# Three fp32r passes instead of one fp32 product for the recurrent term of LSTM layer 3

**Trace summary.** One profiled execution on the slowest core, in us unless ns is written; L12 is line 12 of the kernel. 1 busy time (PEld: TensorE's weight loads), 2 busy tenths in 40 slices (PEclk: granted clock), 3 DMA queues, 4 the chain that ended last, 5 costly groups with the idle time before them and its releaser, 6 DMA issues.

```text
span 153.2 us, 2785 instructions; the slowest of 8 cores (151.5 to 153.2 us)
## 1 busy us (share of the span) xinstructions
PE 144.1 (94%) x872; PEld 117.1 (76%) x872; DVE 129.0 (84%) x441; ACT 117.5 (77%) x317; POOL 30.1 (20%) x54
## 2 busy tenths in 40 slices
PE   5979999999999999999999999999999999978991
PEld 2347665755869968989899989878999997867781
DVE  3559999999989697868699997488897998999893
ACT  3228979979985739985897768564969989999980
POOL 2246356033232953000000000000000031323000
PEclk9999999999999999999999999999999999999999
DMA  3778810000000000000000000000000000000125
GB/s 97 192 165 240 271 57 0 0 2 0 2 0 4 0 0 2 0 4 0 0 0 0 4 4 0 0 0 4 0 0 0 4 0 0 0 0 6 36 83 157
DMA packets 7183, 5.12 MB, mean 33 GB/s; under 512 B 768, under 2 KB 6144, under 8 KB 7168
## 3 DMA queue, kind: packets, MB, share of 16 engines
q1 hardware_dynamic: 7168, 4.94, 11.6%
HBM read 3.89 MB, written 1.05 MB: 32 GB/s over the span
## 4 chain that ended last, share of the span: by engine, by line
PE 66%; ACT 16%; DVE 14%; issue 2%; DVEq 0%; ACTq 0%
PE bank L1134 16%; PE bank L1128 9%; PE bank L1120 9%; PE bank L1122 8%; ACT h L868 6%; PE bank L1010 5%; PE bank L1087 3%; PE bank L1078 3%; PE bank L1095 2%; PE bank L1109 2%; ACT z L926 2%; PE bank L1114 2%; DVE u L731 2%; DVE st L569 2%; DVE u L724 2%
## 5 line engine op out<-in xcount | busy, mean ns | idle before, releaser
L926 ACT ACTIVATE z<-bank,gb 128x128 f32<-128x128 f32 (+3 forms) x102 | 42.6, 462 | 11.9 <-PE bank L1134 6.8
L1134 PE MATMUL bank<-e,WhhT 128*128 128x128 f32 (+2 forms) x160 | 29.9, 331 | 0.2 <-DVE e L796 0.2
L499 POOL TENSOR_TENSOR rs<-ve,half 128x4 f32<-128x4 f32 (+1 forms) x17 | 16.8, 991 | 49.0 <-DVE ve L580 49.0
L1134 PEld LDWEIGHTS bank<-e,WhhT 128*128 128x128 f32 x160 | 23.2, 191 | 3.5 <-DVE e L796 0.5
L1120 PE MATMUL bank<-hH,WihH 128*128 128x256 f32 (+2 forms) x72 | 22.2, 326 | 0.0
L868 ACT ACTIVATE h<-x,nb,rs 128x128 f32<-128x128 f32 x48 | 20.0, 487 | 1.8 <-POOL nb L503 1.7
L1122 PE MATMUL bank<-hH,WihL 128*128 128x256 f32 (+2 forms) x72 | 20.5, 300 | 0.0
L1128 PE MATMUL bank<-hL,WihH 128*128 128x256 f32 (+2 forms) x72 | 17.2, 302 | 0.0
L1120 PEld LDWEIGHTS bank<-hH,WihH 128*128 128x128 f32 x72 | 13.6, 189 | 0.7 <-ACT z L926 0.2
L1122 PEld LDWEIGHTS bank<-hH,WihL 128*128 128x128 f32 x72 | 13.6, 189 | 0.6
L1128 PEld LDWEIGHTS bank<-hL,WihH 128*128 128x128 f32 x72 | 11.6, 188 | 0.7 <-DVE hL L813 0.2
(11 more groups left out here) (147 smaller groups left out, 344.6 us busy)
## 6 DMA issues: line engine op xcount, KB each, us to landing
xin<-in_x SPq DMA_DIRECT2D x8, 128.0 KB, 5.4
WihT<-in_wih_t SPq DMA_DIRECT2D x1, 1024.0 KB, 12.4
out<-xin SPq DMA_DIRECT2D x8, 128.0 KB, 1.8
WhhT<-in_whh_t SPq DMA_DIRECT2D x1, 768.0 KB, 11.7
rows_bc<-in_rows SPq DMA_DIRECT2D x1, 320.0 KB, 7.2
mats<-in_sem_gcn_w SPq DMA_DIRECT2D x1, 320.0 KB, 9.9
graph_t<-in_graph SPq DMA_DIRECT2D x1, 256.0 KB, 4.6
attW<-in_att_w SPq DMA_DIRECT2D x1, 64.0 KB, 9.7
```

The source lines that it names most:

```text
L499: return g.tensor_tensor(rs[c][:, of], ve[c][:, 0, of], half[:, of], ALU.pow)
L926: return a(dst, src, ACT.Tanh, bias=gb[:, p - 1, which:which + 1], scale=(1.0 if which == G else 0.5) * (1.0 if p == 1 else 0.5))
L1134: ins = mm_(dst, weights[:, which * P:(which + 1) * P], x_, start=False, stop=True, skip_group_check=True)
```

**Old kernel.**

| | before |
|---|---|
| median of 3 runs | 154.44 us (154.35 to 154.46) |
| the profiled execution's own time | 154.94 us |
| its span on the slowest core | 153.2 us |
| span of the other cores | 151.5 to 152.6 us |
| PE busy | 144.1 us (94%), 872 matmul records |
| DVE busy | 129.0 us (84%), 441 instructions |
| ACT busy | 117.5 us (77%), 317 instructions |
| POOL busy | 30.1 us (20%), 54 instructions |

**Task.**

```python
def step(carry, x_t):
    h, c = carry
    g = x_t @ Wih.T + h @ Whh.T + bias
    i, f, gg, o = jnp.split(g, 4, axis=-1)
    c = sigmoid(f) * c + sigmoid(i) * jnp.tanh(gg)
    h = sigmoid(o) * jnp.tanh(c)
    return ((h, c), None)
...
for p in range(1, MAX_SKIP + 1):          # MAX_SKIP = 4, N = D = H = 128
    nw = Tv // p
    wins = h[:, :nw * p, :].reshape(Bv * nw, p, Hd)
    last = _lstm_last(Wih[p - 1], Whh[p - 1], bih[p - 1], bhh[p - 1], wins)
    h = h.at[:, jnp.arange(nw) * p + (p - 1), :].set(last.reshape(Bv, nw, Hd))
```

**Patch.** For layer 3 alone, each recurrent product becomes three fp32r passes: high weights by high state, low weights by high state, high weights by low state. The first two passes of all four gates come first (`rig`, `rfo`), then the third pass of all four (`lig`, `lfo`). ScalarE's gates i and g now wait for `lig`, f and o for `lfo`. VectorE writes `h` as fp32r (`h`), then once more in full (`hf`), and subtracts (`hl`). Two constants are added: the high part of `Whh` on ScalarE (`R3H`), the low part on GpSimd (`R3L`). The whole of `PLAN` is new; of it only layer 3's rows are shown.

```diff
+SPLIT = (3,)
...
             if s:
-                pe += [at + "rig", at + "rfo"]
+                pe += [at + "rig", at + "rfo"] + ([at + "lig", at + "lfo"] if p in SPLIT else [])
...
+        if p in SPLIT and not last:
+            dve += [at + "hf", at + "hl"]
...
-            "3.0xig": (82828, 90115), "3.0xfo": (85518, 91975), "3.1xig": (85983, 95642), "3.1xfo": (86913, 96572),
-            "3.1rig": (87843, 97502), "3.1rfo": (88979, 98638), "3.2xig": (91045, 99852), "3.2xfo": (92440, 101490),
-            "3.2rig": (93370, 103080), "3.2rfo": (94506, 104216),
+            "3.0xig": (82191, 89774), "3.0xfo": (85589, 91652), "3.1xig": (86054, 95096), "3.1xfo": (86984, 96026),
+            "3.1rig": (87914, 96956), "3.1rfo": (88534, 97576), "3.1lig": (89154, 98196), "3.1lfo": (89464, 98506),
+            "3.2xig": (90722, 99720), "3.2xfo": (92117, 102018), "3.2rig": (93236, 102948), "3.2rfo": (93856, 103568),
+            "3.2lig": (94476, 104188), "3.2lfo": (94786, 104498),
...
+                elif what == "hl":
+                    dve.wait_ge(*after(stage, "dve", c, at + "hf"))
+                    v.tensor_tensor(hsL[p][c][:, 0:n], h_[:, 0:n], hsH[p][c][:, 0:n], ALU.subtract).then_inc(done, 1)
-                elif what == "h":
+                elif what in ("h", "hf"):
                     dve.wait_ge(*after(stage, "act", c, at + "tc"))
                     a, b = to_[:, 0:n], tc_[:, 0:n]
                     if s < p - 1:
-                        dst = h_[:, 0:n]
+                        dst = (hsH[p][c] if p in SPLIT and what == "h" else h_)[:, 0:n]
...
+            def products_of(p, s):
+                return "x" if s == 0 else "l" if p in SPLIT else "r"
...
-                act.wait_ge(*after("pair", "pe", k, at + ("r" if s else "x") + ("ig" if which in (I, G) else "fo")))
+                act.wait_ge(*after("pair", "pe", k, at + products_of(p, s) + ("ig" if which in (I, G) else "fo")))
...
+            def split_recurrent_products(stage, what, places, p, s, c, n):
+                if what[0] == "r":
+                    pe.wait_ge(*after_const("pool", f"R{p}L"))
+                    return high_products(places, WhhH[p], WhhL[p], hsH[p][c][:, 0:n], ())
+                pe.wait_ge(*after(stage, "dve", c, f"{p}.{s - 1}hl"))
+                return low_products(places, WhhH[p], hsL[p][c][:, 0:n], True)
```

More of the change, by code:

```diff
@@ L73 @@
         "pe": ["warm1", "warm0", "colsum", "brs", "brsW"],
-        "act": ["fh0", "sWH", "Wg0H", "W2H", "W1H"],
+        "act": ["fh0", "sWH", "Wg0H", "W2H", "W1H", "R3H"],
         "dve": ["half", "warm", "identr", "fst", "fag", "fve", "ebH", "in0", "ebL", "colsum", "rsL", "in1", "a_in",
@@ L78 @@
         "pool": ["ones", "zero", "ident", "frs", "fnb", "dg", "sem0", "sem1", "sWL", "Wg0L", "W3L", "W1L", "W2L",
-                 "W4L"],
+                 "W4L", "R3L"],
     },
@@ L107 @@
         "const": {
-            "warm1": (1556,), "warm0": (5872,), "colsum": (8528,), "brs": (34000,), "brsW": (39302,),
+            "warm1": (1556,), "warm0": (5872,), "colsum": (8528,), "brs": (31417,), "brsW": (39748,),
         },
         "front": {
-            "outb": (8754, 12007, 16867, 17333), "inb": (9220, 12473, 18265, 17799),
-            "hT": (9725, 12939, 18731, 21874), "in": (10247, 13379, 19171, 22945),
-            "gates": (11111, 15107, 20114, 26574), "out": (14243, 16003, 21010, 32116),
[3 rows of a table removed]
+            "outb": (8754, 12040, 16451, 19551), "inb": (9220, 12506, 16917, 20017),
+            "hT": (9758, 12972, 18247, 21379), "in": (10280, 14691, 18687, 22330),
+            "gates": (11144, 15555, 20483, 26047), "out": (13827, 17383, 24658, 31519),
[3 rows of a table added]
         },
         "gcn": {
-            "q": (37348, 42706, 50465, 60031), "w0": (42007, 44954, 53330, 63395), "w1": (44050, 46703, 56825, 65156),
-            "w2": (47607, 49036, 59127, 67467),
+            "q": (38844, 42634, 52497, 60102), "w0": (41935, 45025, 54799, 63466), "w1": (44121, 46774, 56896, 65227),
+            "w2": (51593, 48728, 59198, 67538),
         },
         "lstm": {
[5 rows of a table removed]
[5 rows of a table added]
         },
         "pair": {
-            "3.0xig": (82828, 90115), "3.0xfo": (85518, 91975), "3.1xig": (85983, 95642), "3.1xfo": (86913, 96572),
-            "3.1rig": (87843, 97502), "3.1rfo": (88979, 98638), "3.2xig": (91045, 99852), "3.2xfo": (92440, 101490),
-            "3.2rig": (93370, 103080), "3.2rfo": (94506, 104216),
[4 rows of a table added]
         },
         "last": {
[5 rows of a table removed]
[5 rows of a table added]
         },
         "att": {
[5 rows of a table removed]
[5 rows of a table added]
         },
@@ L150 @@
         "const": {
-            "fh0": (808,), "sWH": (19861,), "Wg0H": (20275,), "W2H": (34689,), "W1H": (37930,),
+            "fh0": (800,), "sWH": (19722,), "Wg0H": (21741,), "W2H": (38901,), "W1H": (44810,), "R3H": (51868,),
         },
         "front": {
[6 rows of a table removed]
[6 rows of a table added]
         },
         "gcn": {
-            "qH": (38451, 43809, 51568, 61840), "hin": (52057, 50174, 60259, 68570),
+            "qH": (39947, 43737, 53600, 61364), "hin": (52696, 49831, 60306, 68890),
         },
         "lstm": {
[7 rows of a table removed]
[7 rows of a table added]
         },
         "pair": {
[4 rows of a table removed]
[4 rows of a table added]
         },
         "last": {
[10 rows of a table removed]
[10 rows of a table added]
         },
         "att": {
[5 rows of a table removed]
[5 rows of a table added]
         },
@@ L200 @@
         "const": {
[L201 to L206, removed]
+            "half": (875,), "warm": (876,), "identr": (1613,), "fst": (3334,), "fag": (3831,), "fve": (5199,),
+            "ebH": (6380,), "in0": (6586,), "ebL": (6870,), "colsum": (8953,), "rsL": (9324,), "in1": (9525,),
+            "a_in": (9849,), "out0": (12787,), "out1": (13072,), "a_out": (13396,), "dr": (18635,), "biasH": (18825,),
+            "biasL": (19085,), "W3H": (25402,), "bgH": (27532,), "bgL": (28487,), "nbrs": (32109,), "y1c": (40286,),
+            "gb": (51718,), "gbO": (51926,), "gbIF": (52010,), "W4H": (52088,), "w1": (65037,), "w2": (65235,),
+            "maskr": (104902,), "w2r": (105236,), "w1r": (105426,),
         },
         "front": {
[8 rows of a table removed]
[8 rows of a table added]
         },
         "gcn": {
-            "qL": (40350, 44439, 52499, 63044), "y0": (42975, 45929, 55594, 64363),
-            "y1": (46686, 47874, 57996, 66327), "hinL": (53096, 50804, 61015, 69200),
+            "qL": (40577, 44675, 54502, 61994), "y0": (42903, 45993, 55767, 64434),
+            "y1": (46758, 47945, 58067, 66398), "hinL": (53898, 50461, 61063, 69520),
         },
         "lstm": {
[6 rows of a table removed]
[6 rows of a table added]
         },
         "pair": {
-            "3.0c": (84951, 93023), "3.0h": (87120, 95643), "3.1ig": (90485, 100405), "3.1fc": (90905, 100825),
-            "3.1c": (91446, 101366), "3.1h": (92603, 102424), "3.2ig": (96075, 105409), "3.2fc": (96496, 106124),
-            "3.2c": (97037, 106665), "3.2h": (98095, 107815),
[4 rows of a table added]
         },
         "last": {
[8 rows of a table removed]
[8 rows of a table added]
         },
         "att": {
[6 rows of a table removed]
[6 rows of a table added]
         },
@@ L255 @@
         "const": {
-            "ones": (803,), "zero": (942,), "ident": (1289,), "frs": (4403,), "fnb": (5205,), "dg": (10162,),
-            "sem0": (10565,), "sem1": (10807,), "sWL": (20720,), "Wg0L": (21685,), "W3L": (48156,), "W1L": (49389,),
-            "W2L": (50753,), "W4L": (51986,),
+            "ones": (802,), "zero": (941,), "ident": (1288,), "frs": (5524,), "fnb": (6326,), "dg": (6476,),
+            "sem0": (6879,), "sem1": (7303,), "sWL": (20321,), "Wg0L": (35470,), "W3L": (41837,), "W1L": (45511,),
+            "W2L": (48228,), "W4L": (52586,), "R3L": (53819,),
         },
         "front": {
[3 rows of a table removed]
[3 rows of a table added]
         },
         "att": {
-            "wh1": (132019, 116642, 123411, 128080), "rs3": (135918, 122166, 127120, 130780),
-            "nb3": (137007, 123255, 128209, 131869),
+            "wh1": (132007, 116380, 122954, 128347), "rs3": (135906, 121680, 127108, 130768),
+            "nb3": (136995, 122804, 128197, 131857),
         },
@@ L324, in graph_layers_kernel @@
         WhhT = sb("WhhT", [MAX_SKIP - 1, 4 * P])
+        WhhH = {p: sb(f"WhhH_{p}", [4 * P], F32R) for p in SPLIT}
+        WhhL = {p: sb(f"WhhL_{p}", [4 * P], F32R) for p in SPLIT}
         lb = sb("lb", [2, MAX_SKIP, 4])
@@ L404, in graph_layers_kernel @@
         tf2, hs2 = flat_of(e1)[0::2], flat_of(e1)[1::2]
+        hsH = {p: [sb(f"hsH{p}_{c}", [(CHAINS if p == 2 else 2 * CHAINS) * (P // p)], F32R) for c in range(CHAINS // max(1, p - 1))]
+               for p in SPLIT}
```

(26 more changed lines are left out.)

**Predicted.** The prediction took PE to set the pace, with DVE nearly as full. It summed -1.6 us of PE work and +1.5 us of waits to about nothing: 154.3 us, range 153.3 to 155.3 us.

**After the run.** About level: a run takes 0.39% more time than it did.

The changed kernel took 154.84 us (median of 12 runs, 154.45 to 157.34) and the kernel before, timed beside it, 154.45 us. The ratio is 1.0039, with a 95% interval of 1.0025 to 1.0054: slower by 0.4%, about 0.6 us by the ratio. Ratios are taken over the executions in which no core ran at a lower clock, medians over all, so a ratio here is not exactly the quotient of the two medians beside it.

What follows compares the result with a forecast made beforehand.

Steps and rivals of the forecast that it cites:

- the closing balance: Whole kernel: 1.6 us less PE work against 1.5 us more waits, about nothing, so 154.3 us.
- the reordered earlier stages: Stages ahead of layer 3, newly ordered in the plan: may give or take some tenths of a us.
- The two holes that had been read from the plan: PE waits: after the last pair's `lfo` of step 1 (98.8 to 99.7 us), and 0.6 us before layer 4's first products.
- a wrong frame: Between 84 and 96 us PE, busy 6.00 of 6.00 us, sets the pace; its saved work is weighed against waits.
- the second hole: PE's wait before the first products of layer 4, put at 0.6 us.
- The removed work: Layer 3's recurrent steps: fp32 gates at 2.26 us become 12 passes at 1.86, 0.40 us less a step, 1.6 in all.
- The delay of gate i: Layer 3's recurrent steps: i and g wait for ten passes, 1.55 us instead of 1.13, so ScalarE starts 0.42 us later.
- ScalarE's four readings: Each layer 3 recurrent step: four activations follow the later start, 0.42 us apart or more, 0.53 us each.
- The vector engine's work: Layer 3: four `hf` of about 0.5 us and four subtractions at 0.7, 4.8 us more on a nearly full engine.
- the strongest way to a slower kernel: DVE's 4.8 us delay layer 4's `h` and input splits; the hole before layer 4 grows 1 us, ending at 155.3 us.

**Why the prediction was wrong.**

**The outcome and its main cause.** The kernel became 0.4% slower, ratio 1.0039 (1.0025 to 1.0054), though its matmul work fell by 1.69 us. The main cause: the split held up the recurrence of the second pair of chains through matmul, ScalarE and VectorE in two ways, and PE waited 2.09 us more. First, the high passes of all four gates come ahead, so gates i and g are complete only after ten passes. ScalarE reads gate i 1.74 us after a step's first pass, where it had been 1.33 us after the first fp32 product, and in step 2 gate o 3.83 us after it, where it had been 3.67. Second, the vector engine has eight more operations, and the last four passes wait for their result, the low part of the state. Over the pair's two recurrent steps the recurrence took 11.65 us instead of 11.07. Each of the two by itself is enough to use up the gain. From the first transpose to the vector engine's last record the kernel before took 142.19 us and the changed kernel 142.69. Without the second (the low passes read the high state, and the result lacks the low part) it took 142.66, without the first (the low passes of i and g moved ahead, six passes) 142.52, without both 141.11. This last kernel has all twelve passes in place; reading starts at 1.13 us, the recurrence takes 10.51 us, and it took 153.65 us beside 154.28 (ratio 0.9947). With plain fp32 products and only the reading of i and g put back behind all four products, the kernel took 157.88 us beside 154.28 (ratio 1.0231), so a late reading costs time without any split.

**The step that failed** was the closing balance, "-1.6 from PE, +1.5 from waits, about nothing", with "the reordered earlier stages may give or take some tenths" left at zero. The work was right, but the waits came to +2.09 us. In the new order with the old fp32 products they were 10.86 us, against 10.60 before, so 0.26 us came with the order (0.28 of waits ahead of layer 3) and 1.83 us with the split (12.69). The two holes that had been read from the plan were there, 0.92 and 0.46 us against the 0.9 and 0.6 foreseen. Missing were 0.34 us of smaller waits in layer 3, 0.1 us behind it, and the order. By the whole stretch the new order alone made 0.24 of the 0.50 us (142.19 to 142.69), with each kernel profiled once.

**Behind it stood a wrong frame.** The prediction took PE as what sets the pace, since it was busy 6.00 of 6.00 us, and set its saved work against holes in it. But PE, the wait for gates i and g, and the vector engine with the low part of the state were limits at nearly the same height. In the kernel before, the chain of waits between 90 and 108 us is PE's alone; in the changed kernel 12.1 us of it are the vector engine's, on every core; without the vector engine's extra operations 17.0 us are PE's again. When the second hole was removed by leaving those operations out, the kernel took 142.66 us where the changed kernel takes 142.69: 0.44 us turned up as other waits in layer 4. Holes are not terms that add.

**The removed work was right.** Predicted 0.40 us a step and 1.6 in all, measured 0.42 and 1.69. The Trainium skill, "FP8 and Floating Point Precision", section "TensorE Precision Notes", counts four passes through the array for a true fp32 product; the trace comes near it, with 0.565 us for one gate in fp32 and 0.153 us for one fp32r pass, 3.7 times as much.

**The delay of gate i was right.** Predicted 0.42 us, measured 0.41. That ScalarE's four readings follow 0.42 us apart or more was right too (0.42 to 0.44 us in step 1), and is why f and o gained nothing from PE's earlier end: in step 2 gate f was read 2.61 us after the first pass, before 2.46.

**The vector engine's work was mis-sized, and it was one of two limits.** It was given 4.8 us (a subtraction at 0.7 us) and named as the strongest way to a slower kernel. A subtraction took 0.50 us and all eight operations 4.0. A kernel without them took 155.57 us beside 155.09 (1.003, interval 0.997 to 1.009), on the trace 0.03 us less than the changed kernel, so they alone did not make the kernel slower. But in the changed kernel four of them, 1.88 us, lie on the chain of waits. Once gates i and g could be read after six passes, leaving the eight out was worth 1.41 us (142.52 to 141.11). Whether that is the vector engine's time or PE's wait for the low part is not separated, since both went at once.

**The same hole without a split.** The next step's input products of i and g write into the banks that ScalarE reads. In fp32, 1.13 us of products of f and o covered that reading of 0.97 us for the two gates; in the changed kernel 0.31 us of low passes do. The difference, 0.66 us, and the start of a matmul behind it are the 0.75 us that PE stands. The Trainium skill, "Perfetto Trace Analysis", section "Matmuls", advises to rotate independent matmul groups through different PSUM banks, so that ScalarE's or VectorE's evacuation of one overlaps the next group's matmuls. The trace agrees with that advice: with most of the cover gone, PE was idle for 0.75 us.

**The old order would not have saved it.** The split put into the order of before took 157.58 us beside 155.09 (1.0148). There the second pair's step 2 began 7.27 us after its step 1; in the changed kernel it is 6.14 us, in the kernel before 5.72. In the changed kernel step 1 also starts earlier, at 88.56 us from the first transpose; with the split in the old order it is 89.45, in the kernel before 88.90. The new plan makes the split's delay smaller, by 1.94 us of the whole stretch (144.63 to 142.69), and doesn't remove it.

What stays open: which of the many moved steps ahead of layer 3 cost the 0.28 us of waits was not tried, nor a kernel that keeps the vector engine's eight operations but has no wait for the low part, and neither was a split that is both exact and has i and g ready after six passes without a wait.

**What to carry to other kernels.**

A faster matmul in a recurrence is worth what it does to the time from the state to the first result that the next engine needs; count the passes up to that result, not the passes of the step, and what another engine must do to make their operands. Before work is taken from a full engine, measure the loop through it as well: limits can lie close together. Then holes seen in the engine are no sum of costs, and an edit that takes one limit away and gains nothing has not shown that limit to be harmless. And a phase that looks like plain work may be the cover under which another engine empties a bank.

**What the runs showed that was not expected.**

- Two edits to the changed kernel that alone were worth 0.03 and 0.17 us were worth 1.58 us together: one took the vector engine's extra work and the waiting for the low part away, the other the ten passes, and either left the other standing.
- The rest of the program behind the last state `h` of layer 3's second pair of chains took 42.2 to 42.5 us in eight kernels, in two orders, whose whole times lie 4.1 us apart.
- With plain fp32 products, moving ScalarE's wait for gates i and g behind all four products, with no instruction added, cost 2.81 us (142.43 to 145.24).
- Equal spans don't mean equal kernels: the median core spanned 152.3 us before and after, because the profiled execution of before had its first transpose 0.4 us later; from there on the changed kernel was 0.50 us longer.
